# A QR decomposition by Householder reflections: rows on partitions, replicated columns as weights, and the reflections spread over three earlier stages

## The edit

The reflections are worked on with the rows of `P` on partitions (three blocks of 96 rows). For reflection `j` TensorE uses column `j`, replicated 96 times, as weights against the columns still left: every partition receives all dot products, and a fourth matmul spreads row `j`. VectorE then updates the three blocks. The 64 reflections move: 8 beside the skew rows, 16 beside the beats of layer 0's attention (4 a unit), 40 beside experts 0 and 1 (5 a turn). The 18 steps to Q move from expert 3 to expert 2; the squarings stay. `center_weights` is cut in two, and its bias part comes after the first turn of expert 3. The matrix is loaded at the start.

```diff
-HH_TURN = (6, 6, 4, 0)
-HH_START = (0, 24, 48)
+HH_SKEW = 8
+HH_BEATS = (1, 26, 43, 58)
+HH_MLP = HH_SKEW + 4 * len(HH_BEATS)
+HH_TURN = 5
...
             load_mod(0)
+            sp.dma_start(v_c, dram["p_rows"]).then_inc(s_hh, 16)
+            sp.dma_start(rows_below, dram["c_rows_below"]).then_inc(s_hh, 16)
...
+            def reflection_norm(j):
+                pool.wait_ge(hh_nrm2.sem, hh_nrm2.at(j, 1))
+                nc.gpsimd.tensor_tensor(hh[:, 1:2], hh[:, 0:1], half[:, :], ALU.pow).then_inc(hh_nrm.sem, 1)
...
+            def first_reflection():
+                dve.wait_ge(s_hh, 32)
+                v.tensor_tensor(s(7), v_c[:, 0, 0:1], rows_below[:, 0:1], ALU.mult).then_inc(hh_upd.sem, 1)
+
+            def reflection_begin(j, bank):
...
+                step(v.tensor_copy(dots[:, :, j:D], bank[0:CH, 0:2 * D].rearrange("p (i n) -> p i n", i=2)[:, :, j:D]))
+                dve.wait_ge(hh_step.sem, hh_step.at(j, 1))
+                if HH_SKEW <= j < HH_MLP:
+                    dve.sem_inc(bank_free(0, "H", j), 1)
+                v.scalar_tensor_tensor(out=s(0), in0=r, scalar=r, in1=d, op0=ALU.mult, op1=ALU.add).then_inc(hh_nrm2.sem, 1)
+                step(v.scalar_tensor_tensor(out=s(2), in0=r, scalar=-1.0, in1=r, op0=ALU.mult, op1=ALU.max))
+                step(v.tensor_scalar(s(3), r, 0.0, 2.0, ALU.is_ge, ALU.mult))
+                step(v.tensor_scalar(s(8), d, 0.0, None, ALU.is_gt))
...
+            def reflection_end(j):
...
                 dve.wait_ge(hh_nrm.sem, hh_nrm.at(j, 1))
...
+                upto(4)
+                step(v.scalar_tensor_tensor(out=s(4), in0=s(2), scalar=s(1), in1=s(1), op0=ALU.add, op1=ALU.mult))
+                step(v.scalar_tensor_tensor(out=s(5), in0=s(3), scalar=-1.0, in1=s(1), op0=ALU.add, op1=ALU.mult))
+                upto(5)
+                step(v.reciprocal(s(6), s(4)))
+                upto(6)
+                step(v.tensor_tensor(s(5), s(5), x0, ALU.add))
+                upto(7)
+                step(v.scalar_tensor_tensor(out=cs_all[:, j:j + 1], in0=s(6), scalar=1e37, in1=s(8), op0=ALU.min, op1=ALU.mult))
+                upto(8)
+                if not last:
+                    step(v.scalar_tensor_tensor(out=weights[:, later], in0=dots[:, 1, later], scalar=s(5), in1=dots[:, 0, later],
+                                                op0=ALU.mult, op1=ALU.add))
...
+                step(v.scalar_tensor_tensor(out=v_c[:, 0, j:j + 1], in0=eye[0:CH, j:j + 1], scalar=s(5), in1=s(7),
+                                            op0=ALU.mult, op1=ALU.add))
+                upto(11)
...
+                step(v.tensor_scalar(scaled[:, later], weights[:, later], cs_all[:, j:j + 1], -1.0, ALU.mult, ALU.mult))
+                upto(12)
+                for c in range(NC3):
+                    step(v.scalar_tensor_tensor(out=v_c[:, c, later], in0=scaled[:, later], scalar=v_c[:, c, j:j + 1],
+                                                in1=v_c[:, c, later], op0=ALU.mult, op1=ALU.add))
...
+                upto(15)
+                v.tensor_tensor(s(7), v_c[:, 0, j + 1:j + 2], rows_below[:, j + 1:j + 2], ALU.mult).then_inc(hh_upd.sem, 1)
...
+                    if l == 0:
+                        for i, k in enumerate(HH_BEATS):
+                            j = HH_SKEW + len(HH_BEATS) * u + i
+                            if b == k + 1:
+                                reflection_begin(j, filled(dve, 0, "H", j))
+                            if b == k + 4:
+                                reflection_end(j)
...
             dve.wait_ge(s_skew_b, 16)
+            first_reflection()
             for i in range(8):
+                householder(i)
                 dve.wait_ge(s_skew_mm, i + 1)
...
+                for b in range(B):
+                    j = HH_MLP + HH_TURN * (B * e + b)
+                    for m in range(MH):
+                        if e < 2 and m % 2:
+                            householder(j + m // 2)
+                        if e == 2 and m in (1, 3, 5):
+                            series_term(b * 3 + m // 2)
+                        if e == 2 and m % 2 == 0 and 5 * b + m // 2 < QR_STAGES:
+                            qr_stage(5 * b + m // 2)
+                        if e == 3 and m % 2:
+                            squaring(4 * b + m // 2)
+                    for t in range(TB):
+                        mlp_out(0, b + 4 * e, b, e, t)
+                        if e < 2 and t == 1:
+                            householder(j + 4)
+                    if e == 3 and b == 0:
+                        center_weights(True)
...
-                    center_weights()
+                    center_weights(False)
...
+                    if l == 0 and b in HH_BEATS:
+                        reflection_beside(HH_SKEW + len(HH_BEATS) * u + HH_BEATS.index(b))
...
-            def householder_spread(j):
-
-                pe.wait_ge(hh_pick.sem, hh_pick.at(j, 1))
-                pe.wait_ge(hh_upd.sem, hh_upd.at(j, 0))
-                mmul(psO[:, 0:C], pick, pT_[:, bass.ds(j, C)], start=True, stop=True).then_inc(hh_mm.sem, 1)
+            def reflection_products(j, bank):
+
+                pe.wait_ge(hh_upd.sem, hh_upd.at(j, 1))
+                for c in range(NC3):
+                    column = hh[:, 7:8] if c == 0 else v_c[:, c, j:j + 1]
+                    mmul(bank[0:CH, j:D], column.to_broadcast([CH, CH]), v_c[:, c, j:D], start=(c == 0), stop=(c == NC3 - 1))
+                return mmul(bank[0:CH, D + j:2 * D], eye[0:CH, j:j + 1].to_broadcast([CH, CH]), v_c[:, 0, j:D], start=True, stop=True)
...
             for i in range(8):
+                reflection_of(i)
                 pe.wait_ge(s_skew_w[i % 2], 16 * (i // 2 + 1))
```

More of the change, by code:

```diff
@@ L113, in unit_jobs @@
         at += [(k, ("V", u + 1, t)) for t, k in enumerate((36, 37, 45, 46))]
+    if l == 0:
+        at += [(k, ("H", HH_SKEW + len(HH_BEATS) * u + i)) for i, k in enumerate(HH_BEATS)]
     if u:
@@ L229, in build @@
         consts = sb("consts", [P, 2 * TB])
-        half = sb("half", [D, 1])
+        half = sb("half", [CH, 1])
+        hh = sb("hh", [CH, 12])
         mx = [sb(f"mx{i}", [P, TB * G]) for i in range(2)]
@@ L323, in build @@
         ps = ctx.enter_context(nc.psum_tensor("ps", [P, 8, 512], F32))
+        reflect = b_qk[0:CH, :]
+        v_c = reflect[:, 0:NC3 * D].rearrange("p (c n) -> p c n", c=NC3)
+        rows_below = reflect[:, NC3 * D:(NC3 + 1) * D]
+        cs_all = reflect[:, (NC3 + 1) * D:(NC3 + 2) * D]
+        cs = cs_all[0:D, :]
+        weights, scaled = (reflect[:, (NC3 + i) * D:(NC3 + i + 1) * D] for i in (2, 3))
+        dots = reflect[:, (NC3 + 4) * D:(NC3 + 6) * D].rearrange("p (i n) -> p i n", i=2)
         psS, psM, sums = ps[:, 0:4, :], ps[:, 4:6, :], ps[:, 3, :]
@@ L348, in build @@
         s_lin = sem("rotation_inputs_loaded")
+        s_hh = sem("reflection_inputs_loaded")
+        s_bqk = sem("normed_bias_loaded")
         s_out = sem("output_stored")
@@ L417, in build @@
         x2_ready = signal("dve", "x_after_mlp", TB)
-        hh_pick = signal("pool", "householder_row_picked", 1)
-        hh_mm = signal("pe", "householder_column_spread", 1)
-        hh_step = signal("dve", "householder_steps", 11)
+        hh_mm = signal("pe", "householder_products", 1)
+        hh_step = signal("dve", "householder_steps", 15)
         hh_nrm2 = signal("dve", "householder_norm2", 1)
         hh_nrm = signal("pool", "householder_norm", 1)
-        hh_w = signal("dve", "householder_weights", 1)
         hh_upd = signal("dve", "householder_applied", 1)
@@ L628, in _ @@
             load_expert(1, 0)
+            sp.wait_ge(s_lin_dve, 9)
+            sp.dma_start(b_qk[:, :], dram["L2_b_qk"].partition_broadcast(P)).then_inc(s_bqk, 16)
             sp.wait_ge(f2_mm.sem, f2_mm.at(16, 0))
@@ L711, in plain_unit @@
                 i0, more = NG * (B * l + u), u + 1 < B
+                j0 = HH_SKEW + len(HH_BEATS) * u
+                if l == 0:
+                    reflection_norm(j0)
                 if u:
@@ L718, in plain_unit @@
                     add_projected(l, u - 1, 0)
+                if l == 0:
+                    reflection_norm(j0 + 1)
                 divide_sums(i0)
@@ L726, in plain_unit @@
                     add_projected(l, u - 1, 3)
+                if l == 0:
+                    reflection_norm(j0 + 2)
                 if u:
@@ L731, in plain_unit @@
                     root(l, "T1", u + 2)
+                if l == 0:
+                    reflection_norm(j0 + 3)
                 divide_sums(i0 + 2)
@@ L805, in _ @@
             root(0, "T1", 0)
+            for j in range(HH_SKEW):
+                reflection_norm(j)
             attention(0)
[L808 to L815, removed]
+            for j in range(HH_MLP, D):
+                reflection_norm(j)
             root(1, "T1", 0)
@@ L917, in attention @@
                     act.wait_ge(rt_z.sem, rt_z.at(B, 0))
-                act.wait_ge(s_attw[l], 80 if l == 1 else 64)
```

(134 more changed lines are left out.)

11 lines of the change are left out of this document (1 added, 10 removed).

## What the kernel has to compute

```python
def _L1_cond_ref(x, cond, P, W, b):
    N, D, COND_DIM = (288, 64, 288)
    def _rotation(cond, W, b):
        v = jax.nn.silu(cond) @ W.T + b
        iu, ju = jnp.triu_indices(D, k=1)
        A = jnp.zeros((cond.shape[0], D, D), dtype=v.dtype)
        A = A.at[:, iu, ju].set(v).at[:, ju, iu].set(-v)
        return expm(A)
    U, _ = jnp.linalg.qr(P)
    R = _rotation(cond, W, b)
    z = jnp.einsum('btn,nd->btd', x, U)
    z_rot = jnp.einsum('btd,bde->bte', z, R)
    x_rot = x + jnp.einsum('btd,nd->btn', z_rot - z, U)
    return x_rot

def reference(...):
    x = _L0_cond_ref(x, cond_1152, ...)   # layer 0: attention, 4 experts (all computed, top 2 weighted)
    x = _L1_cond_ref(x, cond_1152, ...)   # rotation of a 64-dimensional subspace
    x = _L2_cond_ref(x, cond_1152, ...)   # layer 1: attention with normed q and k, MLP
    x = _L3_cond_ref(x, cond_1152[:, None, :], ...)   # layer 2: attention, MLP
    return x
```

## Baseline

| | value |
|---|---|
| time, median of 3 runs | 2458.43 us (2458.06 to 2460.74) |
| profiled execution, its own time | 2458.0 us |
| its span in the trace | 2456.2 us |
| busy over the span: TensorE, VectorE, ScalarE, GpSimd | 2176.6, 1151.8, 703.7, 321.5 us |
| beats of layer 0, 340 to 430 us: busy TensorE, VectorE | 85.71, 60.24 of 90 us, granted clock 0.96 |
| expert 2, 835 to 1009 us: busy TensorE, VectorE | 174.00, 86.75 of 174 us, granted clock 1.00 |
| first turn of expert 3, 1009 to 1065 us: busy TensorE | 46.84 of 56 us, granted clock 0.91 |
| rest of expert 3, 1065 to 1203 us: busy TensorE | 132.02 of 138 us, granted clock 1.00 |

### Profiler output for the unedited kernel

One profiled execution on the slowest core, in us unless ns is written; L12 is line 12 of the kernel. 1 busy time (PEld: TensorE's weight loads), 2 busy tenths in 40 slices (PEclk: granted clock), 3 DMA queues, 4 the chain that ended last, 5 costly groups with the idle time before them and its releaser, 6 DMA issues.

```text
span 2456.2 us, 27633 instructions
## 1 busy us (share of the span) xinstructions
PE 2176.6 (89%) x10100; PEld 1082.1 (44%) x10100; DVE 1151.8 (47%) x3026; ACT 703.7 (29%) x1241; POOL 321.5 (13%) x450
## 2 busy tenths in 40 slices
PE   6689999699999999899986788787899799998799
PEld 4223433345555565455563324233456333333455
DVE  1366666166556644423325666573112366665111
ACT  0045545311110111010101444554110155556111
POOL 0111121111111100000012222211000112121000
PEclk9789999799999999999986899999998799999899
DMA  6522231200100100100103222320201333231000
GB/s 170 169 93 84 91 112 49 78 29 1 44 3 1 47 1 1 47 1 1 38 1 101 90 67 90 97 72 24 72 1 47 102 96 110 69 111 51 5 20 20
DMA packets 134878, 141.46 MB, mean 58 GB/s; under 512 B 22339, under 2 KB 123695, under 8 KB 133583
## 3 DMA queue, kind: packets, MB, share of 16 engines
q1 hardware_dynamic: 134023, 139.10, 18.3%
q10 hardware_dynamic: 720, 0.59, 0.1%
HBM read 93.28 MB, written 45.29 MB: 56 GB/s over the span
## 4 chain that ended last, share of the span: by engine, by line
PE 60%; issue 17%; DVE 8%; DMA 7%; POOL 3%; ACT 2%; SPq 1%; POOLq 0%; ACTq 0%; DVEq 0%
PE ps L1917 12%; PE ps L1884 10%; PE ps L1740 6%; PE ps L1716 5%; PE ps L1725 4%; PE ps L1749 4%; DVE mx L1033 4%; PE ps L1665 3%; PE ps L1639 2%; PE ps L1891 2%; PE ps L1583 2%; DMA q_parts<-arena 2%; PE ps L1572 2%; DMA arena<-inverse_sums 1%; DMA arena<-arena 1%
## 5 line engine op out<-in xcount | busy, mean ns | idle before, releaser
L1033 DVE TENSOR_REDUCE mx<-ps 128x1 f32<-128x512 f32 x768 | 501.7, 682 | 294.1 <-PE ps L1716 291.0
L885 ACT ACTIVATE arena<-ps 128x512 f32<-128x512 f32 x768 | 430.0, 600 | 448.9 <-PE ps L1725 446.1
L1716 PE MATMUL ps<-arena 108*128 108x512 bf16 x768 | 309.5, 406 | 64.7 <-DVE mx L1033 45.1
L1725 PE MATMUL ps<-arena 111*128 111x512 bf16 x768 | 299.1, 396 | 21.0 <-DMA arena<-arena 12.7
L1917 PE MATMUL ps<-w_a,arena 128*128 128x288 f32 x1152 | 285.8, 408 | 0.0
L1884 PE MATMUL ps<-h2T,w_a 128*128 128x512 f32 x576 | 269.2, 611 | 2.8 <-ACT h2T L839 2.3
L1917 PEld LDWEIGHTS ps<-w_a,arena 128*128 128x128 f32 x1152 | 216.9, 190 | 73.2 <-issue 12.1
L944 ACT ACTIVATE arena<-ps,w_a 128x512 f32<-128x512 f32 x144 | 88.1, 688 | 474.9 <-PE ps L1891 474.9
L1740 PE MATMUL ps<-arena 128*32 128x512 f32 x1536 | 213.0, 628 | 2.1 <-ACT arena L885 2.1
L1725 PEld LDWEIGHTS ps<-arena 111*128 111x128 bf16 x768 | 74.7, 99 | 236.1 <-ACT arena L885 116.2
L1242 DVE TENSOR_TENSOR tmp<-ps,w_a 128x288 f32<-128x288 f32 x64 | 29.1, 455 | 317.6 <-PE ps L1917 317.6
(11 more groups left out here) (205 smaller groups left out, 2091.2 us busy)
## 6 DMA issues: line engine op xcount, KB each, us to landing
arena<-k_parts SPq DMA_DIRECT2D x48, 432.0 KB
arena<-q_parts SPq DMA_DIRECT2D x48, 432.0 KB
arena<-inverse_sums SPq DMA_DIRECT2D x48, 256.0 KB
q_parts<-arena SPq DMA_DIRECT2D x24, 384.0 KB, 3.0
k_parts<-arena SPq DMA_DIRECT2D x24, 384.0 KB, 3.5
q_parts<-arena SPq DMA_DIRECT2D x24, 256.0 KB, 3.9
k_parts<-arena SPq DMA_DIRECT2D x24, 256.0 KB, 3.6
arena<-in_L_w_mod SPq DMA_DIRECT2D x3, 1944.0 KB, 11.3
```

What stands on the lines that cost most here:

```text
L885: nc.scalar.activation(pT[:, step % 2, j * N:(j + 1) * N], ps[:, k % 3, :], ACT.Exp, scale=SCALE).then_inc(exp_done, 1)
L1033: v.tensor_reduce(m[:, t * G + j:t * G + j + 1], psM[:, k % 2, :], AX_X, ALU.max).then_inc(max_done, 1)
L1716: mmul(psM[:, k % 2, :], qT[n % RING][0:KM, j, t * P:(t + 1) * P], kT[n % RING][0:KM, j, :], start=True, stop=True).then_inc(max_mm, 1)
L1725: mmul(ps[:, k % 3, :], kT[n % RING][0:KS, j, kb * P:(kb + 1) * P], qT[n % RING][0:KS, j, :], start=True, stop=True).then_inc(s_mm, 1)
```

## Expected

TensorE's stream was taken as the bound except beside the skew rows, where it waits and VectorE's last row gates attention. Terms 14 + 17 - 2 - 24 + 7 = +12, shaded to +7, gave 2465 us (2446 to 2484, eight times in ten).

## Measured

New time over old: 1.0042, so close to no change.

The changed kernel takes 2466.26 us (median of 20 runs) against 2455.76 us before (20 runs): a ratio of 1.0042, 95% interval 1.0027 to 1.0058, so 10.5 us slower.

What follows compares the result with a forecast made beforehand.

Steps and rivals of the forecast that it cites:

- Beside the skew rows: Before attention: eight reflections, each a closed loop of about 4.8 us, end at about 87 us instead of 73.6: +14 us.
- Beside the beats: Layer 0's attention: 16 reflections of 0.8 us cost about 13 us of TensorE, plus 4 of stalls: +17 us.
- The shading of 5 us: Sum lowered from +12 to +7 us, because some of the beats' cost would fall into TensorE's 5% idle time.
- Experts 0 and 1: Five reflections of 0.8 us replace six of about 0.7 a turn: -2 us.
- Expert 3: Without the steps to Q its turns take an estimated 42 us each: -24 us.
- expert 2: Loses four reflections a turn (-11), takes the steps to Q (+14) and a shorter first stall (+4): +7 us.
- The rival side: Beats absorb reflections almost wholly, skew-row loop takes 4 us: +8 and +3 against -19, about 2450 us; faster by over 0.2%: 0.28.

## Looking back

### Why the prediction was right, with errors that cancelled

The direction and the size were right: +7 us was forecast, from 2458.4 to 2465, and +10.5 measured, from 2455.8 to 2466.3, a ratio of 1.0042 (1.0027 to 1.0058). The main cause is the attention stream of layer 0: its stretch grew from 402.6 to 446.1 us, and with its 16 reflections moved to the experts and nothing else changed it took 397.4 us and the kernel 2431.6 us, a ratio of 0.988 to the kernel before. But the sum, +12 before it was shaded to +7, met the +11.8 of the two profiled executions by luck: it was 26.5 us too low in this stretch and 26.7 us too high in the others together.

- **Beside the skew rows, +14 us forecast, +12.1 measured.** The mechanism was as described: the first product waits until VectorE has normed its rows (5.5 us), then TensorE, VectorE and GpSimd form a closed loop of 4.2 us a reflection, where 4.8 was estimated. With all reflections moved away the rows were stored at 71.4 instead of 85.1 us.

- **Beside the beats, +17 us forecast, +43.5 measured.** This is the term that was mis-sized. It was made of 13 us of TensorE for the matmuls, at 0.8 us for each of 16 reflections, and 4 us of waits, because the second half of a reflection (the twelve VectorE operations behind the norm, which update the matrix) holds VectorE for over 2 us while TensorE may be only two tiles of maxima ahead. The 13 us were right: the 16 reflections' own matmuls took 13.3 us. The other 30.2 us had been priced at 4: TensorE's idle time grew by 13.6 us, and all its other instructions together took 16.6 us longer, at a granted clock of 0.87 instead of 0.92, which the sum had put at nothing. The mechanism named, the second half that holds VectorE, was the right one: the run that kept the matmuls and left out most of the second half had a stretch 27.3 us shorter, and the kernel took 2441.3 us.

  The waits were longer than assumed because one price was taken for all places. Three of the four longest waits for maxima (2.3, 3.0 and 3.9 us) come where the second half of a reflection stands on VectorE in the same beat as a value tile (VectorE's copy of a tile of the attention's values), in two of them with normalised rows as well: there TensorE has run out of side work. The fourth (3.2 us) comes where GpSimd's instructions stretch the second half. With the second half one beat earlier, still in one piece, the kernel took 2447.4 us; cut in three parts from that beat on, 2443.5; cut in two parts but not earlier, 2453.8. That it is TensorE's missing side work which makes the place bad is read from the timelines; no run shows it alone.

  The clock was left out altogether. After a wait of 2.99 us TensorE's granted clock was 0.56 for the next 6.5 us, and over the whole stretch the same 1984 TensorE instructions took 376.0 us with the piece in its place and 361.3 with three parts, at 0.87 and 0.91 of the clock: 14.7 of the 20.6 us between these two kernels are slower instructions, and only 5.9 are idle time. That the clock falls because of the waits is read from the order of events; no run held the clock alone. Waits for maxima may not be all of it: without most of the second half no wait for maxima from the second unit on was over 1.4 us, and the clock was still 0.89, against 0.93 without reflections in the beats.

- **The shading of 5 us for idle time in the beats went the wrong way.** TensorE's idle time in the stretch, part of which was to absorb the reflections, grew from 56.5 to 70.1 us.

- **Experts 0 and 1, -2 us forecast, -15.5 measured.** Five reflections replace six in each of eight turns. The old one kept TensorE for 0.68 us and once a turn made it wait another 0.85 us for VectorE, which the list of waits before shows (6.8 us in 8 times) and the sum left out. The new one, with ever fewer columns left, takes 0.6 to 0.7 us and has no such wait. With about 0.05 us less for each of the five that stay, that is an estimated 8 x (0.68 + 0.85 + 5 x 0.05) = 14 us.

- **Expert 3, -24 us forecast, -26.4 measured, and expert 2, +7 forecast, +1.0 measured.** Without the steps to Q the turns of expert 3 take 41.4 us each, where 42 was estimated; its first took 57.0 before, with the centring of the weights ahead of the steps. In expert 2 the steps cost less than the 14 us assumed: TensorE's busy time fell by 1.9 us, and 16 old reflections of 0.68 us are 10.9 less, which leaves an estimated 9 for the steps; its idle time rose by 2.9, where 4 was assumed. These two are read from the traces and were not tried one by one.

The rival side, that the beats would absorb the reflections, is refuted by the stretch that grew by 43.5 us.

### What to carry to other kernels

Price work beside a stream by the slot it stands in, not by the engines' busy shares: set the longest time in which the side engine serves no tile of the stream against what the stream's producer can do meanwhile. Here 2.9 us without service made TensorE wait 2.99 us where it had no side work, and 0.98 and then 1.03 us where it had 1.9 us of its own. Look also at the granted clock of the stretch behind a long wait (2.3 to 3.9 us here) before pricing it: all in all the slower instructions cost 16.6 us, the longer idle time 13.6. And when a sum comes out right, check its terms: here errors of +26 us in one stretch and -27 us in the others hid each other, and moving 16 reflections out of the stream took the kernel from a ratio of 1.0042 to 0.9883.

### What the runs showed of the hardware

A VectorE instruction of one element per partition that takes 0.15 us took 1.20 us while a GpSimd multiplication of 1.26 us ran, and ended with it. In the timeline of the changed kernel:

```profile
277.78 1.26 POOL L700 TENSOR_TENSOR arena<-arena 128x512 f32<-128x512 f32 x1 [4.34 <-DMA arena<-inverse_sums]
277.86 1.20 DVE L1416 TENSOR_TENSOR hh<-b_qk 96x1 f32<-96x1 f32 x1
```

The Trainium skill, page "SBUF — State Buffer", section "Who interferes with whom", says that a VectorE instruction with two SBUF inputs contends with a GpSimd instruction that reads SBUF, and that the ports which they share are an exclusive lock. This trace agrees: 277.86 + 1.20 is 279.06, and GpSimd's instruction, which began first, ends at 279.04. Such meetings lengthen a chain of tiny operations on VectorE, and they have a part in the two longest of TensorE's waits for maxima: ahead of the one of 3.2 us the first operation of the second half took 1.30 us instead of 0.21, and ahead of the one of 3.9 us two normalisations took 1.64 us instead of 0.76, each beside such a multiplication. It is not the main cause here: VectorE's busy time in the stretch, which holds these meetings, is much the same in the kernel with three parts as in the changed one (271.5 and 270.1 us), and that kernel is 23 us faster.
